# Retention scores in four row groups of 32 partitions, and no meeting of all engines between the heads and the context attention

## What was changed

In the retention the queries are spread into two masked copies, of the even and the odd heads (`odd_even`), and the scores are made by four matmuls over 32 rows and 256 columns for each half of the features, each row group into a bank of its own. One semaphore step tells of all sixteen heads, where before each half of the features had its own. The causal product keeps its size and reads four banks. The output rows of a tile go to the free half of bank 3, and those of the last tile stay in bank 6; the wait that kept bank 6 free moves from the scores to the weighing.

Between the heads and the context attention of layer 0 the meeting of all engines is taken out. The first softmax of the context attention starts ahead of the last head's normalisation, which is called between its maximum and its subtraction. TensorE's first projection in that stage and SyncE's loads wait for that normalisation.

```diff
--- before.py
+++ after.py
@@ -346,7 +346,8 @@
         half_turn = sbR("half_turn", [P, 2 * D])
         spaced = sbR("spaced", [P, 2, HG, 4, DH])
         qkT = sbR("qkT", [P, 2 * KC, P])
-        qbd = sbR("qbd", [P, KC, 4, P])
+        qbd = sbR("qbd", [P, KC, 2, P])
+        odd_even = sbR("odd_even", [P, 2])
         wS = sbR("wS", [P, KC, HG, P])
         State = sbR("State", [P, KC, P])
         newS = sbR("newS", [P, KC, P])
@@ -362,7 +363,8 @@
 
         e_ld, e_dt, e_br, e_w = (sem(n) for n in ("e_ld", "e_dt", "e_br", "e_w"))
         e_fa, e_ln, e_tx, e_xt, e_vc, e_rd, e_tq, e_x1 = (sig(n) for n in ("e_fa", "e_ln", "e_tx", "e_xt", "e_vc", "e_rd", "e_tq", "e_x1"))
-        e_qk, e_ro, e_x0, e_s, e_m, e_gv = (sig(n, 2) for n in ("e_qk", "e_ro", "e_x0", "e_s", "e_m", "e_gv"))
+        e_s = sig("e_s")
+        e_qk, e_ro, e_x0, e_m, e_gv = (sig(n, 2) for n in ("e_qk", "e_ro", "e_x0", "e_m", "e_gv"))
         e_av, e_sq, e_su, e_st, e_va = (sig(n) for n in ("e_av", "e_sq", "e_su", "e_st", "e_va"))
         e_gr, e_no, e_y, e_b, e_rs = (sig(n) for n in ("e_gr", "e_no", "e_y", "e_b", "e_rs"))
 
@@ -435,7 +437,7 @@
             eng.dma_start(dst, src).then_inc(loaded, 16)
             NLOAD[0] += 16
 
-        MET = (0, 5, 10, 13, 18)
+        MET = (0, 0, 5, 8, 13)
 
         def meet(eng, n):
 
@@ -677,10 +679,10 @@
                 ins = v.bn_aggr(mv[:, t, :], stats[:, t, :])
             ins.then_inc(done.sem, 1)
 
-        def dve_cross(v, c, layer, scale_last=None, add_last=None):
+        def dve_cross(v, c, layer, scale_last=None, add_last=None, last_head=None):
             S2 = ps[:, 0:2, :].rearrange("p r (h k) -> p (r h) k", k=SC)
 
-            def softmax(u, U, j):
+            def softmax(u, U, j, between=None):
 
                 v.wait_ge(x_s.sem, x_s.upto(U, j + 1))
                 if layer == 0:
@@ -690,6 +692,8 @@
                 else:
                     c(v.tensor_tensor(S2, S2, mask1_f[:, u // 4:u // 4 + 1, :].to_broadcast([P, H, SC]), ALU.add))
                 c(v.tensor_reduce(mxx[:, j, :], S2, AX.X, ALU.max))
+                if between:
+                    between()
                 v.wait_ge(x_pt.sem, x_pt.upto(U - 1, 2 * j + 2))
                 v.tensor_tensor(pr[:, j, :, :], S2, mxx[:, j, :].unsqueeze(2).to_broadcast([P, H, SC]),
                                 ALU.subtract).then_inc(x_sm.sem, 1)
@@ -728,7 +732,7 @@
                 if layer == 1 and i == 0:
                     scale_last()
                 if here(i):
-                    softmax(i, U, 0)
+                    softmax(i, U, 0, last_head if i == 0 else None)
                 if layer == 0 and i == 0:
                     v.wait_ge(x_wa.sem, x_wa.upto(1))
                     add_rows(1, OWN, x_ra, 1)
@@ -907,6 +911,8 @@
             def project_prev(u):
                 pe.wait_ge(x_oa.sem, x_oa.upto(u))
                 pe.wait_ge(x_ra.sem, x_ra.upto(u - 1))
+                if u == 1:
+                    pe.wait_ge(h_no.sem, h_no.upto(B * H - 1))
                 pe_out_rows(pe, oT1, woA, OWN, x_wa)
 
             def turn_out(u, U):
@@ -1567,6 +1573,10 @@
         E_LOADS = 11 * 16
         on = lambda t: 0 <= t < NT
 
+        def output_of(t):
+
+            return ps[:, 6, 0:D] if t == NT - 1 else ps[:, 3, D:2 * D]
+
         def pe_retention(pe):
             def turn(t):
                 pe.wait_ge(e_ln.sem, e_ln.upto(t))
@@ -1598,20 +1608,19 @@
                 for m in range(KC):
                     made = (e_x0, e_x1)[m]
                     pe.wait_ge(made.sem, made.upto(t))
-                    pe.wait_ge(e_m.sem, e_m.upto(t - 1, m + 1))
+                    pe.wait_ge(e_m.sem, e_m.upto(t - 1))
                     if m == 0:
                         pe.wait_ge(e_st.sem, e_st.upto(t - 1))
                         pe.wait_ge(e_gv.sem, e_gv.upto(t - 1, 1))
-                    else:
-                        pe.wait_ge(e_rs.sem, e_rs.upto(t - 2))
-                    for r in range(2):
-                        rows = slice(64 * r, 64 * r + 64)
-                        ins = pe.matmul(ps[:, 4 + 2 * m + r, :], qkT[rows, KC + m, :],
+                    for r in range(4):
+                        rows = slice(32 * r, 32 * r + 32)
+                        ins = pe.matmul(ps[:, 4 + r, m * 256:m * 256 + 256], qkT[rows, KC + m, :],
                                         qbd[rows, m, :, :].rearrange("p h q -> p (h q)"), start=True, stop=True)
-                    ins.then_inc(e_s.sem, 1)
+                ins.then_inc(e_s.sem, 1)
 
             def weigh(t):
                 alone = t % TB == 0
+                pe.wait_ge(e_rs.sem, e_rs.upto(t - 2))
                 pe.wait_ge(e_sq.sem, e_sq.upto(t - 1))
                 pe.wait_ge(e_vc.sem, e_vc.upto(t))
                 if not alone:
@@ -1645,7 +1654,7 @@
             def out_rows(t):
                 pe.wait_ge(e_no.sem, e_no.upto(t))
                 for m in range(KC):
-                    ins = pe.matmul(ps[:, 6, 0:D], oTR[:, m, :], woR[:, m, :], start=(m == 0), stop=(m == KC - 1))
+                    ins = pe.matmul(output_of(t), oTR[:, m, :], woR[:, m, :], start=(m == 0), stop=(m == KC - 1))
                 ins.then_inc(e_y.sem, 1)
 
             keep_going(pe, 20, TURN)
@@ -1705,8 +1714,8 @@
                 act.wait_ge(e_tq.sem, e_tq.upto(t))
                 act.copy(qkT[:], ps[:, 1, :].rearrange("p (k q) -> p k q", k=2 * KC)).then_inc(e_x0.sem, 1)
                 act.wait_ge(e_x0.sem, e_x0.upto(t, 1))
-                for a in range(4):
-                    ins = act.activation(qbd[:, 0, a, :], qkT[:, 0, :], ACT.Copy, scale=hmask4[:, a:a + 1])
+                for a in range(2):
+                    ins = act.activation(qbd[:, 0, a, :], qkT[:, 0, :], ACT.Copy, scale=odd_even[:, a:a + 1])
                 ins.then_inc(e_x0.sem, 1)
 
             act.wait_ge(e_w, 3)
@@ -1735,10 +1744,12 @@
                                        op0=ALU.mult, op1=ALU.mult).then_inc(e_fa.sem, 1)
 
             def masked(t, m):
-                v.wait_ge(e_s.sem, e_s.upto(t, m + 1))
+                v.wait_ge(e_s.sem, e_s.upto(t))
                 v.wait_ge(e_av.sem, e_av.upto(t - 1))
-                v.tensor_tensor(wS[:, m, :, :], ps[:, 4 + 2 * m:6 + 2 * m, :].rearrange("p r (h q) -> p (r h) q", h=4),
-                                causal[:].unsqueeze(1).to_broadcast([P, HG, P]), ALU.mult).then_inc(e_m.sem, 1)
+                v.tensor_tensor(wS[:, m, :, :].rearrange("p (r h) q -> p r h q", h=2),
+                                ps[:, 4:8, m * 256:m * 256 + 256].rearrange("p r (h q) -> p r h q", h=2),
+                                causal[:].unsqueeze(1).unsqueeze(1).to_broadcast([P, 4, 2, P]), ALU.mult)\
+                    .then_inc(e_m.sem, 1)
 
             b4 = lambda a: a.rearrange("p (g r e) -> p g r e", r=DH // 2, e=2)
 
@@ -1788,12 +1799,13 @@
             def added(t):
                 v.wait_ge(e_y.sem, e_y.upto(t))
                 v.wait_ge(e_b.sem, e_b.upto(t))
-                v.tensor_tensor(xr[:, t, :], xr[:, t, :], ps[:, 6, 0:D], ALU.add).then_inc(e_rs.sem, 1)
+                v.tensor_tensor(xr[:, t, :], xr[:, t, :], output_of(t), ALU.add).then_inc(e_rs.sem, 1)
                 v.wait_ge(e_rs.sem, e_rs.upto(t))
                 c(row_stats(v, t))
                 if t % TB == TB - 1:
                     begin_factors(v, t + 1 - TB, t + 1, x_fia)
 
+            c(v.tensor_reduce(odd_even[:], hmask[:].rearrange("p (g a) -> p a g", a=2), AX.X, ALU.add))
             v.memset(spaced[:].rearrange("p s j a d -> p (s j a d)"), 0.0).then_inc(e_w, 1)
             dve_set_up(v, c, 1)
             rows_back(0)
@@ -1869,8 +1881,8 @@
 
             def queries(t):
                 pool.wait_ge(e_x0.sem, e_x0.upto(t, 1))
-                pool.tensor_tensor(qbd[:, 1, :, :], qkT[:, 1:2, :].to_broadcast([P, 4, P]),
-                                   hmask4[:].unsqueeze(2).to_broadcast([P, 4, P]), ALU.mult).then_inc(e_x1.sem, 1)
+                pool.tensor_tensor(qbd[:, 1, :, :], qkT[:, 1:2, :].to_broadcast([P, 2, P]),
+                                   odd_even[:].unsqueeze(2).to_broadcast([P, 2, P]), ALU.mult).then_inc(e_x1.sem, 1)
 
             def factors(t):
                 pool.wait_ge(e_gv.sem, e_gv.upto(t))
@@ -1964,7 +1976,7 @@
                     for sl in range(4):
                         sp.wait_ge(h_ld[sl].sem, h_ld[sl].upto(B * H // 4 - 1))
                 sp_weights0(sp, hh // 2, hh // 2, (range(0, 2), range(2, 3))[hh % 2])
-            meet(sp, 1)
+            sp.wait_ge(h_no.sem, h_no.upto(B * H - 1))
             sp_retention(sp)
             sp_rows(sp, 0)
             meet(sp, 2)
@@ -2015,7 +2027,6 @@
                 for s in range(2):
                     split_max(2 * i + s, s)
             pool_first_rows(pool, c)
-            meet(pool, 1)
             pool_cross(pool, c, 0)
             meet(pool, 2)
             pool_experts0(pool)
@@ -2079,7 +2090,6 @@
                 for hh in range(4):
```

(6 more changed lines are left out.)

## What the kernel has to compute

```python
# layer 0, self attention: 2 batches x 16 heads, softmax over all keys
attn = (einsum('bhqc,bhkc->bhqk', q1, k_eff1) + einsum('bhqc,bhkc->bhqk', q2, k_eff2)) * scale
out = einsum('bhqk,bhkd->bhqd', softmax(attn), v) ... @ Wo
# layer 0, context attention: 64 context rows per batch, 16 heads
scores = where(mask, einsum('bhsd,bhtd->bhst', qh, kh) / sqrt(DK), -1000.0)
out = einsum('bhst,bhtd->bhsd', softmax(scores), vh) ... @ Wo.T + bo
# layer 1, retention: 16 heads of 16
Q, K = xpos_rotate(Q), xpos_rotate(K)
QK = einsum('bihd,bjhd->bhij', Q, K)
R = einsum('bhij,bjhd->bihd', QK * D[None], V)      # D: decay per head, causal
y = group_norm(R, gamma, beta, h) @ WO
```

## Baseline

| | |
|---|---|
| time, median of 3 runs | 1707.44 us (1706.25 to 1709.11) |
| profiled execution, its own time | 1711.54 us |
| its span in the trace | 1709.7 us |
| mean granted clock of TensorE | 0.965 |
| PE busy | 1563.4 us (91%) |
| DVE busy | 977.8 us (57%) |
| ACT busy | 583.6 us (34%) |
| POOL busy | 405.6 us (24%) |

### Its profile

One profiled execution on the slowest core, in us unless ns is written; L12 is line 12 of the kernel. 1 busy time (PEld: TensorE's weight loads), 2 busy tenths in 40 slices (PEclk: granted clock), 3 DMA queues, 4 the chain that ended last, 5 costly groups with the idle time before them and its releaser, 6 DMA issues. The chain is left out here.

```text
span 1709.7 us, 31257 instructions
## 1 busy us (share of the span) xinstructions
PE 1563.4 (91%) x10625; PEld 1105.4 (65%) x10626; DVE 977.8 (57%) x1754; ACT 583.6 (34%) x1161; POOL 405.6 (24%) x544
## 2 busy tenths in 40 slices
PE   6999999999989816999999999999989949999996
PEld 5734343343467615777777777865657649999995
DVE  6678888888679775122111221378879863444443
ACT  3277777777645400111111111033446500000000
POOL 1000000000122103142322211156652103333331
PEclk9999999999999957999999999999999969999998
DMA  2112221111411111133431331200024126666674
GB/s 75 38 44 68 57 57 47 42 47 42 158 32 38 50 44 41 16 96 105 105 87 28 96 87 16 65 1 2 1 79 157 50 91 180 176 176 180 181 183 118
DMA packets 89077, 134.90 MB, mean 79 GB/s; under 512 B 17568, under 2 KB 66080, under 8 KB 88832
## 3 DMA queue, kind: packets, MB, share of 16 engines
q1 hardware_dynamic: 73824, 113.05, 21.0%
q0 software_dynamic: 15168, 20.72, 7.6%
HBM read 98.00 MB, written 20.84 MB: 70 GB/s over the span
## 5 line engine op out<-in xcount | busy, mean ns | idle before, releaser
L2163 DVE TENSOR_REDUCE mx<-ps 128x1 f32<-128x1024 f32 x256 | 300.3, 1215 | 59.1 <-PE ps L2260 59.1
L1331 PE MATMUL ps<-xTe,wide 128*128 128x320 f32 x1024 | 277.6, 433 | 1.5 <-DVE hTe L1400 0.9
L1331 PEld LDWEIGHTS ps<-xTe,wide 128*128 128x128 f32 x1024 | 194.2, 190 | 82.3 <-DVE hTe L1400 1.4
L1400 DVE TENSOR_TENSOR hTe<-prT,ps 128x320 f32<-128x320 f32 x128 | 62.4, 488 | 213.5 <-ACT prT L1372 208.3
L2062 ACT ACTIVATE wide<-ps 128x512 f32<-128x512 f32 x256 | 139.3, 599 | 64.7 <-PE ps L2269 64.7
L2062 ACT ACTIVATE turns_of_use<-ps 128x512 f32<-128x512 f32 x256 | 139.6, 601 | 59.0 <-PE ps L2269 58.9
L2269 PE MATMUL ps<-QS,KS 99*128 99x512 bf16 x512 | 153.8, 381 | 0.7 <-ACT turns_of_use L2062 0.3
L1490 PEld LDWEIGHTS ps<-xw_all,w1t 128*128 128x128 f32 x1248 | 145.3, 192 | 3.6 <-issue 1.0
L1490 PE MATMUL ps<-xw_all,w1t 128*128 128x128 f32 x1248 | 145.8, 275 | 1.2 <-issue 0.7
L1372 ACT ACTIVATE prT<-ps 128x320 f32<-128x320 f32 x128 | 56.1, 438 | 261.7 <-PE ps L1331 260.0
L1507 PE MATMUL ps<-wide,hTm 128*128 x624 | 141.0, 379 | 0.0
(11 more groups left out here) (310 smaller groups left out, 2331.1 us busy)
## 6 DMA issues: line engine op xcount, KB each, us to landing
w1t<-in_L_ffn_w SPq DMA_DIRECT2D x39, 1024.0 KB
wide<-in_L_ffn_gate_weight SPq DMA_DIRECT2D x8, 1024.0 KB
wide<-_L_ffn_ff_pre_act_weight SPq DMA_DIRECT2D x8, 1024.0 KB
wide<-L_ffn_ff_post_act_weight SPq DMA_DIRECT2D x8, 1024.0 KB
wide<-in_L_ffn_w SPq DMA_DIRECT2D x1, 8192.0 KB, 27.3
QS<-wide SPq DMA_DIRECT2D x192, 32.0 KB, 2.0
KS<-wide SPq DMA_DIRECT2D x192, 32.0 KB, 2.0
VS<-V_all SPq DMA_DIRECT2D x32, 128.0 KB, 2.1
```

Of the source, the lines that this page charges most:

```text
L1331: ins = pe.matmul(ps[:, 3 + 2 * (q % 2) + n, 0:HC], wt[:, k, f * P:f * P + P], xTe[:, k, hf * HC:hf * HC + HC], start=(k == 0), stop=(k == ...
L1400: v.tensor_tensor(hTe[:, f, hf * HC:hf * HC + HC], sgt[:, q % 2, :], ps[:, 4 + 2 * (q % 2), 0:HC], ALU.mult).then_inc(f_m.sem, 1)
L2163: v.tensor_reduce(mx[:, s, t:t + 1], ps[:, 2 * (t % 2):2 * (t % 2) + 2, :], AX.XY, ALU.max).then_inc(h_rm.sem, 1)
```

## A guess before measuring

TensorE and VectorE were taken to bound each retention tile by turns, in a loop of 9.29 us. From 1707.4 us, 11.5 (retention) and 1.2 (seam) came off, giving about 1694.7 us, range 1687 to 1704.

## Measured

Faster: a run takes 0.65% less time than it did.

| | before | after |
|---|---|---|
| median of 4 runs, us | 1708.28 (1706.25 to 1710.06) | 1697.55 (1692.70 to 1701.77) |
| profiled execution, its own time | 1711.54 | 1701.77 |
| its span | 1709.7 | 1699.9 |
| ratio after / before | | 0.9935, 95% interval 0.9912 to 0.9958 |

By the medians the changed kernel is 10.7 us faster, where 12.7 us were forecast; the time lies inside the range. The profiled execution of the changed kernel was the slowest of its four, and that of the kernel before is slower than all of its four.

The account below looks back on a forecast made before the run.

Parts of the forecast that it names:

- Four row groups run side by side: Retention scores: sixteen passes of 256 columns run four abreast, taking 1.0 to 1.1 us instead of 1.99.
- The way I gave in which the change could have been slower: Retention scores: row-group passes don't overlap, 3.4 us of scores, some 1.6 us more a tile, 1732 us; slower 0.06.
- One signal for all the scores costs nothing: Retention: both causal products wait for all scores, yet begin about 1.25 us after the scores start, against 1.23 before.
- From the products to the rotation: Retention loop: VectorE's wait for a projection queued behind the scores goes, gaining 0.35 us ahead of the rotation.
- The shorter spread: Retention, ahead of the scores: two copies end ScalarE 0.64 us sooner; the loop gains about 0.45 us there.
- The tile and the sum: Retention: 0.8 us gained leaves some 8.5 us a tile, from 9.29; fifteen intervals give about 11.5 us.
- The seam: Between heads and context attention: two softmax passes, about 2.2 us, move ahead of the last normalisation; projection waits; 1.2 us counted.

## Review

### Why the prediction was right, and where it missed

**Main cause.** The retention goes through a loop of TensorE, VectorE, GpSimd and ScalarE once for each of sixteen tiles, and the time of one turn fell from 9.29 to 8.54 us: 0.55 us of it with the scores, which take 1.15 us of TensorE and not 1.99, and 0.20 us with ScalarE's shorter copies. From the first causal product to the last that made 10.7 to 10.8 us, in two pairs of traces. With only the retention changed the kernel kept 8.54 us a tile, and its median was 11.5 us under the kernel before on the same chip (by the ratio 12.8 us, 9.2 to 16.4). The length of the scores is what counts in it: issued twice, at 2.01 us and not 1.15, they made the tile 9.39 us and the loop 141.4 us (140.3 before, 129.5 after the change), and the kernel took 1712.2 us, as much as the kernel before on the same chip (1712.9).

**Four row groups run side by side: right.** I took 1.0 to 1.1 us for sixteen passes of 256 columns over 32 rows each, from sixteen passes in four column groups (1.05 us); they took 1.15 us, where eight passes of 512 columns over 64 rows had taken 1.99, and a second sixteen behind them added 0.86 us, 0.054 us a pass. The way I gave in which the change could have been slower, sixteen passes one after another in 3.4 us, didn't happen. "TensorE: Matmul & The Clock Gate" of the Trainium skill (Part 3, the measured speedup) gives a speedup of 3.07 for four row tiles of K=32 and N=512; by the page four row groups overlap, and this trace agrees in kind, with 1.99 us turned into 1.15 on going from two groups to four.

**One signal for all the scores costs nothing: right, because the scores are shorter.** I expected the causal products 1.25 us after the start of the scores, against 1.23 before when they waited for half of them; it is 1.27. With scores of 2.01 us it would have cost: the products then waited for all of them, and the tile took 9.39 us, 0.10 more than before the change. What the faster scores bring comes out behind: the rotation had waited 0.35 us for a projection that queued behind the scores, and waits no more. From the products to the rotation 0.43 us went, where I had said 0.35.

**The shorter spread: right in kind, too large.** I counted about 0.45 us ahead of the scores, out of 0.54 us for which TensorE's weight path had stood idle there. From the rotation to the next scores only 0.36 us went. With ScalarE's two copies put back, unread, the tile took 8.74 us, so their removal is worth 0.20 us of the 0.59 us by which they are shorter. What took their place is TensorE's own order: four passes of output rows start 0.06 us after the copies do and keep it for 1.13 us, and the load of the scores shows 0.33 us of issue ahead of it and no longer the copies. The rest, 0.16 us, is there with the copies put back too and comes with the shorter scores: TensorE is through with its queue sooner, so the transposes of the rotated queries and keys start 0.05 us after GpSimd's half of the rotation and no longer 0.24 us after it, behind the state products. I hadn't counted that.

**The tile and the sum: near.** I gave some 8.5 us a tile and 11.5 us over fifteen intervals (fifteen times my 0.8 us would have been 12.0); 8.54 us and 10.7 to 10.8 us were measured. The loop lost less than fifteen times 0.75 us, 11.3, since not every turn is alike: in the changed kernel three of the fifteen took 8.8 to 8.9 us and two 8.1 to 8.2, and before three took 9.15. That the tile came out within 0.05 us is in part luck: the copies gave 0.25 us less than I counted, and the 0.16 us ahead of the transposes, with 0.08 us more ahead of the rotation, made up for nearly all of it.

**The seam: near for the total, by a term that I didn't have.** I counted 1.2 us, the 2.2 us of softmax taken forward less the wait of a projection for the last normalisation. That wait was there (0.94 us), and the projection started only 0.66 us sooner after the first scores. But the addition behind that projection, the first sum of the second pair of row tiles, came 2.15 us sooner all the same, and 1.48 us of it is that the projection took 1.97 us and not 3.45: the granted clock of TensorE was 0.88 in this stretch in the kernel before, and 0.51, so nearly all at 1.2 GHz, while the projection ran; without the meeting it was 1.00. What I didn't have either is that much of it is given back: at the end of the context attention the clock can fall in a pause of TensorE or right behind it, and where it did, only 0.4 to 1.3 us of the 2.2 us was left when the routing began (131.5 to 132.1 us from the first context scores with the old seam, 130.8 to 131.2 with the new one). So where the clock fell the 1.2 us came out about right, by luck, for other reasons than I gave; and with the seam alone changed, over ten executions, the kernel was 5.0 us (2.7 to 7.4) faster, which the 1.2 us doesn't cover.

**Why 10.7 us and not 12.4.** The first comparison showed 10.7 us (7.2 to 15.0). At the start of the kernel, which the change doesn't touch, one VectorE instruction of 0.35 us took 4.39 us in the changed kernel's profiled execution and 0.95 us in that of the kernel before, and the first context scores came 3.3 us later. With the same wait added to both kernels, so that the collision can't happen, they took 1709.06 and 1696.67 us, 12.4 us apart. Their traces are 12.7 us apart: 0.4 us ahead of the seam, where the code is the same, 0.9 us from there to the first causal product, 10.7 us in the retention loop, 0.5 us in the context attention behind it and 0.1 us behind that. The stretch of the 0.9 us differed by 2.9 us between two traces with the same seam (647.3 and 644.4 us), so only the 10.7 us are the change's beyond doubt. The forecast sum of 12.7 us stands near that, with the loop 0.8 us too large and small gains outside it that I hadn't counted, not all of which need be the change's.

**Left open.** At the end of the context attention of layer 0 TensorE's clock fell in six of eight traces and not in two, both with the new seam, where the stretch was 4.0 to 4.3 us shorter than with the new seam and a fallen clock. Five traces against three don't show whether the change has a part in it. The mean granted clock of the single executions speaks for it: those two traces have 0.969, the six others 0.964 or 0.965, and 0.968 or more was seen in ten of 33 executions with the new seam and in none of 50 with the old one, where 0.967 was the highest. Where in the kernel the clock was up, these means don't tell.

### What to carry to other kernels

When a loop goes over several engines, cut one turn of it into stretches between named starts, before and after, and ask of each idle time what stands right behind the releaser that you take away: here the copies of ScalarE were 0.59 us shorter, and TensorE's own output rows let only 0.20 us of it through. Splitting a narrow contraction into four row groups paid here because an engine waited behind the last of the matmuls: with that wait in the loop, every 0.86 us of scores was 0.85 us of tile. And when a difference of ten microseconds is measured on executions that differ by eight, find the instruction that varies and pin it in both kernels: here one added wait took the slowest execution of the kernel before from 1713.4 to 1709.6 us on one chip, its spread from 6.3 to 2.6 us, and made two traces comparable stretch by stretch.

### What the runs showed of the hardware

**VectorE held up by fills of GpSimd.** In five of the six traces without the added wait a VectorE multiply by a scalar, 128x256 float32 from SBUF to SBUF, took 4.28 to 4.54 us, until GpSimd had got through its fills of V_all; its twin 0.8 us earlier took 0.35 us, and in the sixth, that of the kernel before, it took 0.95 us. It isn't held for one fill: all sixteen, 3.96 us in all, went first. With the fills moved behind it, it took 0.34 and 0.35 us, while the batch statistics that then ran beside the fills kept their length (1.41 us for four in both cases). "SBUF — State Buffer" of the Trainium skill (Who interferes with whom) says that such an operation can, in the modes that use both pairs of ports, meet GpSimd at the pair that they share, and that whoever issues first keeps it for a whole instruction while the other stands still. The trace agrees that VectorE stands still, and shows it waiting through sixteen fills in a row. By the recorded starts the order doesn't decide it. In the kernel with the seam alone changed VectorE began 0.07 us ahead of GpSimd's first fill and still took 4.54 us:

```profile
11.80 4.54 DVE L2122 TENSOR_SCALAR turns_of_use<-turns_of_use,qsm 128x256 f32<-128x256 f32 x1
11.87 0.54 POOL L2001 MEMSET V_all<- 128x256 f32 x1 [7.97 <-issue]
```

In the kernel before it began 0.06 us ahead and took 0.95 us, and there the sixteen fills took 4.47 us and not 3.96: both were held up a little.

**A pause can cost twice.** In the 3 us ahead of the projection TensorE stood idle for 0.49, 0.68 and 0.72 us with the meeting of all engines (the 0.68 us at the meeting), and for 0.49 and 0.94 us without it. Then the clock went too: the eight passes of the projection took 3.45, 3.58 and 3.64 us in the three traces that have the meeting, and 1.96 or 1.97 us in all five without it.
